# A two-layer graph network kernel: one partial-sum bank evicted six tiles sooner in ScalarE's order, and projections of the second pass placed by a minimum distance

### What is the reference?

```python
h = relu(layernorm(x))
x1 = swish((adj @ h) @ W0 + b0)          # first pass over adj
x2 = swish((adj @ x1) @ W0 + b0)         # second pass
x = x + x2
h = relu(layernorm(x))
d = sum(adj + eye, axis=1) ** -0.5
x = x + (((adj + eye) * d[:, None] * d[None, :]) @ h) @ W1.T + b1   # third pass
```

### What does the change do?

`early_out(c)` stands after ScalarE's count of tile 17c + 2 instead of 17c + 8. In the second pass, and at the start of the third, the projection stands after the block with index `PROJECT_BLOCK[k]` of its step instead of index 6 (indices count from 0). `project_blocks` gives 6, 6, 26, 6, 26, 6, 26, 6, 26, 10, 26, 14, 26, 18, 26, 22 for the steps of the second pass, 26 for the first of the third and 6 for the rest.

```diff
-EARLY_OUT_LAG = 8
+EARLY_OUT_LAG = 2
...
+def project_blocks():
+
+    sizes = [sum(len(list(piece.blocks())) for piece in PIECES if piece.step == k) for k in range(2 * NC)]
+    at = [6]
+    for k in range(1, 2 * NC):
+        at.append(min(max(6, PROJECT_GAP - (sizes[k - 1] - at[k - 1])), sizes[k] - 2))
+    return at
+
+
+PROJECT_GAP = 28
+PROJECT_BLOCK = project_blocks()
...
                 piece_blocks = list(piece.blocks())
+                if first_of_step:
+                    of_step = 0
                 for at, (j, g, k8) in enumerate(piece_blocks):
...
-                    if first_of_step and at == 6:
+                    if of_step == PROJECT_BLOCK[k]:
                         project(NC + k - 1, w_sb[:, 0:D] if k <= NC else w_sb[:, D:2 * D])
                         if k == 0:
                             degree_columns(NC - 2)
                     if m == 2 and at == 6:
                         degree_columns(NC - 1)
+                    of_step += 1
                 last.then_inc(slot_used, 1)
```

### What does the profiler show before the change?

The page is one execution under the profiler, slowest core; times in us unless marked ns, Lnnn a source line. Parts: engine busy times, 40 slices in busy tenths (PEclk is TensorE's granted clock), DMA queues, the critical chain, the costliest instruction groups (busy, mean ns, idle before and its releaser), DMA issues.

```text
span 1542.7 us, 18073 instructions
## 1 busy us (share of the span) xinstructions
PE 1407.3 (91%) x6598; PEld 655.9 (43%) x6598; DVE 965.9 (63%) x2271; ACT 628.0 (41%) x751; POOL 33.6 (2%) x30
## 2 busy tenths in 40 slices
PE   2567989999999999998799888799999999999998
PEld 0223434444444444343344444344444444444444
DVE  5989998999987977584754655677523332332331
ACT  5887887888776767555540111222100000000000
POOL 1100000000000000000000000010000000000000
PEclk9899999999999999999999999999999999999999
DMA  8699999999998997775740111111100000000000
GB/s 302 271 346 402 402 400 397 393 400 405 401 369 363 360 363 294 310 300 213 310 172 28 35 35 41 62 62 42 34 15 21 21 14 21 21 14 21 21 14 22
DMA packets 77164, 297.71 MB, mean 193 GB/s; under 512 B 5648, under 2 KB 38928, under 8 KB 44304
## 3 DMA queue, kind: packets, MB, share of 16 engines
q1 hardware_dynamic: 58304, 284.71, 47.5%
q10 hardware_dynamic: 18768, 11.80, 2.4%
HBM read 284.69 MB, written 11.80 MB: 192 GB/s over the span
## 4 chain that ended last, share of the span: by engine, by line
PE 73%; DVE 11%; DMA 8%; ACT 4%; issue 3%; SPq 0%; POOL 0%; DVEq 0%; ACTq 0%
PE acc_ps L525 19%; PE acc_ps L526 19%; PE acc_ps L468 9%; PE acc_ps L469 9%; DMA ring<-adj 8%; PE early_ps L440 6%; PE early_ps L441 5%; PE z_ps L423 3%; ACT unused L633 3%; DVE marks L762 2%; PE kept_ps L449 2%; PE kept_ps L450 2%; DVE ring L292 1%; ACT node_b L594 1%; DVE count_a L797 1%
## 5 line engine op out<-in xcount | busy, mean ns | idle before, releaser
L633 ACT ACTIVATE unused<-ring 128x2048 uint8<-128x2048 uint32 x256 | 488.6, 1908 | 125.4 <-DMA ring<-adj 114.6
L468 PE MATMUL acc_ps<-marks,node_a 128*128 128x512 fp8e4 x1024 | 394.5, 385 | 74.0 <-DVE node_a L755 48.8
L469 PE MATMUL acc_ps<-marks,node_a 128*128 128x512 fp8e4 x1024 | 394.3, 385 | 1.7 <-issue 1.7
L525 PE MATMUL acc_ps<-ring,node_a 128*128 128x512 fp8e4 x1024 | 388.1, 379 | 0.0
L526 PE MATMUL acc_ps<-ring,node_a 128*128 128x512 fp8e4 x1024 | 388.1, 379 | 0.0
L762 DVE TENSOR_SCALAR marks<-ring 128x2048 uint8<-128x2048 f32 x256 | 314.5, 1229 | 58.8 <-DMA ring<-adj 27.8
L292 DVE TENSOR_SCALAR ring<-bits 128x256 uint32<-128x256 uint32 (+1 forms) x784 | 159.0, 276 | 169.0 <-PE acc_ps L526 168.9
L468 PEld LDWEIGHTS acc_ps<-marks,node_a 128*128 128x128 f16 x1024 | 101.3, 99 | 214.2 <-issue 102.1
L674 ACT ACTIVATE nT<-acc_ps 128x512 f32<-128x512 f32 x16 | 9.6, 597 | 433.9 <-PE acc_ps L526 433.9
L440 PE MATMUL early_ps<-marks,node_b 128*128 128x512 fp8e4 x416 | 160.4, 386 | 18.6 <-ACT stage L610 18.6
L525 PE MATMUL acc_ps<-ring,node_b 128*128 128x512 fp8e4 x416 | 162.0, 389 | 0.0
(11 more groups left out here) (111 smaller groups left out, 952.5 us busy)
## 6 DMA issues: line engine op xcount, KB each, us to landing
ring<-adj SPq DMA_DIRECT2D x256, 1024.0 KB, 7.6
xch<-x SPq DMA_DIRECT2D x16, 256.0 KB, 2.9
xn_scratch<-xnew ACTq DMA_DIRECT2D x16, 256.0 KB, 2.3
xch<-xn_scratch SPq DMA_DIRECT2D x16, 256.0 KB, 2.8
out<-xnew ACTq DMA_DIRECT2D x16, 256.0 KB, 2.3
part_scratch<-stage ACTq DMA_DIRECT2D x13, 256.0 KB, 7.3
marks<-part_scratch SPq DMA_DIRECT2D x13, 256.0 KB, 3.0
b_sb<-b SPq DMA_DIRECT2D x2, 64.0 KB, 6.4
```

The lines of the kernel that those rows point to most:

```text
L468: nc.tensor.matmul(acc_ps[c % 2][:, :], hi_of(node_a16, j), byte, start=(j == 0), stop=False)
L469: last = nc.tensor.matmul(acc_ps[c % 2][:, :], lo_of(node_a16, j), byte, start=False, stop=(j == NB - 1))
L525: nc.tensor.matmul(into[:, :], hi_of(node, j), byte.bitcast(E4), start=opens, stop=False)
L633: nc.scalar.activation(unused[:, :], slot(g).bitcast(U32), ACT.Sign, accum_out=nz_count[:, g:g + 1]).then_inc(counted, 1)
```

### What were the times without the change?

| | |
|---|---|
| median of 3 runs | 1545.54 us |
| the profiled execution | 1544.59 us, span 1542.7 us |
| TensorE matmul busy | 1407.3 us (91%) |
| VectorE, ScalarE busy | 965.9 us (63%), 628.0 us (41%) |
| DMA, in 102 to 317 us and 317 to 580 us | 399 and 379 GB/s |
| TensorE busy, 317 to 580 us | 263.0 of 263 us |
| TensorE busy, 850 to 1137 us (second pass) | 251.8 of 287 us |
| TensorE busy, 1137 to 1542 us (third pass) | 399.9 of 405 us |

### Did it help?

Change in run time: -3.3%.

The changed kernel takes 1496.07 us (median, 1494.35 to 1496.21) beside 1545.63 us for the kernel before: ratio 0.9673, 95% interval 0.9657 to 0.969, so 49.6 us less. The prediction said 1502 us, range 1493 to 1514.

A forecast was written before the change was run, and what follows sets the result against it. The prediction took TensorE's work to set the time from about 317 us on; 1545.5 us less 25 us (first pass) and 20 us net (second pass) gave 1500.5 us, stated as 1502 us, range 1493 to 1514.

The forecast's parts named there:

- First pass: Late chunks: evicting the inline bank six tiles sooner removes 18.6 us of TensorE waits and slow matmuls, 25 us gained.
- Second pass: Later projections remove waits for nT and slow matmuls, 45 us, against 25 us of new cost: 20 us net gain.
- The old loss: Second pass: nine nT waits of 18.8 and 16.4 us plus 10 us of slow projection and matmuls, 45 us.
- The new waits: Second pass: TensorE waits for pieces not unpacked until finish_second is through, plus some nT waits, 23 us.
- 2 us of `nT` waits in steps 5 and 7: Second pass, steps 5 and 7: some 2 us of nT waits, as three pieces are unpacked first.
- The slow clock behind the new waits: Second pass: slow clock adds 2 us to the 23 us of new waits, making 25 us.
- the sum (1500.5 us): Whole kernel: 1545.5 us less 25 us in the first pass and 20 us in the second, third unchanged.
- the 1.5 us added to the sum as a margin: Whole kernel: the forecast was stated as 1502 us where the terms summed to 1500.5 us.
- The way to slower: Chunks 3 to 11: ScalarE's earlier wait delays counts and loads, 5 us each, plus 5 us starved pieces; about 1551 us; slower 0.03.

The follow-up runs named there:

- the kernel in which almost no wait was left: Against the changed kernel, VectorE unpacks one more piece behind sums_in of steps 1 to 15 and one less behind finish_second; 1472.83 us.

### Why was the prediction right, and which of its terms missed?

The main cause: TensorE sets the time from about 317 us on, and the change took 53.8 us of its waits away (18.6 us for ScalarE's copy of the inline bank in the first pass, 35.2 us for the next projection's input `nT` in the second and at the start of the third), and 13.7 us of busy time with them, nearly all of it matmuls at half speed; it put 20.0 us of new waits in their place. With 1.3 us by which TensorE was already ahead at 560 us this makes 48.8 us, and the profiled spans differ by 48.5 us. The medians differ by 49.6 us; predicted were 43.6 us.

- **First pass, forecast 25 us, measured 27.0 us.** The step was that ScalarE evicted the inline bank too late only because of the counts that stood ahead of it, and that its own waiting would cost nothing. The first is shown. With the eviction sooner and nothing else changed the kernel took 1518.9 us beside 1544.3, with no such wait left. With the eviction four tiles sooner instead of six it took 1495.7 us, as the changed kernel: the four waits of 1.52, 3.61, 5.70 and 7.80 us were one to four counts behind ScalarE's copy of the finished chunk, 2.09 us for each further count. Of the 27.0 us, 18.6 are these waits, 7.1 slow matmuls behind three of them, and 1.3 us the lead at 560 us, whose cause is not shown. The second holds as far as it was put to the test: ScalarE's waits for TensorE at its two copies rose only from 61.1 to 73.4 us. The Trainium skill, "PSUM — Partial Sum Buffer", section "Engine vs sequencer instructions", says that the queues of ScalarE, VectorE and GpSimdE are strict FIFO. The trace agrees: before the change, in chunk 15, the last matmul into the inline bank had started at 754.03 us, and its eviction started at 768.30 us, only after the copy of the finished chunk and four counts, which took 8.2 us.
- **Second pass, forecast 20 us net, measured 22.6 us, and 1.1 us given back in the third.** The step was that projections placed further apart remove TensorE's waits for `nT`. With the later projections alone the kernel took 1521.9 us beside 1544.3, and 1.4 us of these waits were left. The old loss was put at 45 us, 35 of waits and 10 of slow matmuls. The waits were 35.2 us; the slow matmuls cost 11.7 us, 1.7 us more than forecast, by TensorE's busy time of the second pass before (216.97 us) against that of the kernel in which almost no wait was left (205.28 us) for 1017 matmuls each.
- **The new waits, forecast 23 us, measured 20.0 us.** The step was that VectorE unpacks nothing until `finish_second` is through, so that a late projection starves TensorE of pieces. That is the mechanism: with one more piece unpacked ahead of `finish_second`, while VectorE is idle anyway, all eight piece waits went and the kernel took 1472.8 us beside 1544.3. The sizes were a bit high. Four waits that I put at 1.7 us were 1.21, the fifth was 1.90; 5.1 and twice 3.4 us were 5.19, 3.21 and 3.47. Of the 2 us of `nT` waits in steps 5 and 7 only 0.71 us came, in step 7, and another 0.72 us that I had not counted came in step 15.
- **The slow clock behind the new waits, forecast 2 us: the term that was too small.** It is 4.3 us: 12 matmuls behind the wait of 5.19 us and 8 behind that of 3.47 us started 0.43 us apart instead of 0.215. By busy time it is 5.1 us (210.37 against 205.28 us); I estimate that the rest comes from the stops themselves, since the last matmul ahead of each shows its whole 0.38 us. I took waits of about 3.5 us to be nearly free in clock. Behind the wait of 3.47 us the granted clock fell from its full level (2.4 GHz) to half (1.2 GHz), though only six matmuls after TensorE had resumed; TensorE's timeline of the changed kernel:

```profile
1005.23 0.38 PE L540 MATMUL acc_ps<-ring,node_b 128*128 128x512 fp8e4 x1 [3.47 <-DVE ring L305]
...
1006.31 0.44 PE L541 MATMUL acc_ps<-ring,node_b 128*128 128x512 fp8e5 x1
1006.54 0.63 PE L540 MATMUL acc_ps<-ring,node_b 128*128 128x512 fp8e4 x1
1006.97 0.63 PE L541 MATMUL acc_ps<-ring,node_b 128*128 128x512 fp8e5 x1
```

The starts are 0.215 us apart before it and 0.43 us apart from 1006.54 on. This miss (2 to 3 us) and the high figure for the new waits (3.0 us) cancel, which is luck. The 4.4 us by which the sum (1500.5 us) was off are nearly those of the first pass (2.0 us) and of the slow matmuls behind the old waits (1.7 us); the 1.5 us added to the sum as a margin went the wrong way.

- **The way to slower, about 1551 us, did not come.** Its step was that ScalarE, waiting sooner for TensorE, would hold back the loads. ScalarE waits 67.5 us ahead of the eviction now, but it had waited most of that ahead of its other copy before; both together rose by only 12.3 us. The loads were not held back: from 102 to 317 us, where the DMA engines are busy throughout, they moved 403 GB/s beside 399 before, and from 300 to 560 us TensorE is busy for all of the 260 us. With the eviction four tiles sooner instead of six both waits together were 59.7 us, and the time was the same (1495.7 us).

### What carries over to other kernels?

- On an engine that works in order, look at what stands between an item and the event that releases it. Here the waits were whole counts of 2.09 us, and only the moves up to the copy that waits for TensorE anyway counted; going two tiles further gave nothing and, within 2.5 us, cost nothing. A wait that appears at the moved item may have left another item of the same engine: add up both before calling it new.
- Spreading two dependent items moves the wait if the engine that serves them also prepares the work in between: ask how many prepared blocks follow the late item, and compare that with the service time (here 17 blocks or 7.3 us against 7.2 + 1.6 us). Preparing one piece more in the idle time ahead of the service gave another 23 us (1472.8 us).
- Price a wait of TensorE with the matmuls behind it: in the second pass before, 34.2 us of waits cost 11.7 us more.

### What did the runs show of the hardware?

The same wait need not have the same price. At the same place, the end of step 8, TensorE waited 3.2 us in three kernels. In the changed one the next matmuls ran at full clock throughout (starts 0.21 us apart); with the later projections alone eight matmuls ran at about half of it, and the second pass was 230.3 instead of 228.6 us long. TensorE's timeline of that kernel:

```profile
957.06 0.38 PE L540 MATMUL acc_ps<-ring,node_b 128*128 128x512 fp8e4 x1 [3.21 <-DVE ring L305]
957.27 0.53 PE L541 MATMUL acc_ps<-ring,node_b 128*128 128x512 fp8e5 x1
957.59 0.63 PE L540 MATMUL acc_ps<-ring,node_b 128*128 128x512 fp8e4 x1
958.02 0.63 PE L541 MATMUL acc_ps<-ring,node_b 128*128 128x512 fp8e5 x1
```

With the eviction four tiles sooner it was slow too (230.1 us). The first pass has the same: behind the wait of 3.61 us for the copy of the inline bank 14 matmuls of the kernel before ran at half clock, and none with the later projections alone, though the code of the first pass and the wait are the same. In all 31 matmuls behind the waits for that copy were slow before and 23 in the other kernel, which is 1.7 of the 2.7 us by which its first pass ended sooner. First the kernel before, then the one with the later projections alone:

```profile
639.55 0.59 PE L440 MATMUL early_ps<-marks,node_b 128*128 128x512 fp8e4 x1 [3.61 <-ACT stage L610]
639.93 0.63 PE L441 MATMUL early_ps<-marks,node_b 128*128 128x512 fp8e5 x1
```

```profile
638.56 0.38 PE L453 MATMUL early_ps<-marks,node_b 128*128 128x512 fp8e4 x1 [3.61 <-ACT stage L626]
638.77 0.38 PE L454 MATMUL early_ps<-marks,node_b 128*128 128x512 fp8e5 x1
```

From 560 us on, waits of 4.02 us and longer were followed by matmuls at half clock each time in these traces, waits of up to 2.73 us never; what decides in between was not tested.
